# First attention layer of a four-layer decoder kernel: from single tiles to pairs of tiles, with value products behind the scores

## The chip, the cores and the metric

One core of one Trainium2 chip runs the whole kernel. The metric is device time in microseconds for one execution. The engines are TensorE (PE, with its weight loads as PEld), VectorE (DVE), ScalarE (ACT), GpSimd (POOL) and SyncE (SP), which issues the DMAs. Each engine works through its own instruction list in order; they meet at semaphores. About 1% is what a measurement of this kernel tells from no change.

## What is computed

`x` is 2 x 1024 tokens of 256 numbers, `ctx_768` a context of 2 x 154 rows of 192. Four layers follow each other, each on the normalized x and added to it behind a gate:

```
x = x + tanh(g_xattn[0]) * L0_xattn(layernorm(x), ctx)   # 16 heads of 64, softmax over the 154 keys of x's own batch
x = x + tanh(g_ffn[0])   * L0_ffn(layernorm(x))          # 8 experts, the best 2 of each token
x = x + tanh(g_xattn[1]) * L1_xattn(layernorm(x), ctx)   # 8 heads of 128, softmax over all 308 keys
x = x + tanh(g_ffn[1])   * L1_ffn(layernorm(x))          # three coupling cycles
# attention: q = x@Wq, k = ctx@Wk, v = ctx@Wv, p = softmax(q k^T * scale), out = (p v)@Wo + bo
```

## The kernel before, in words

The 2048 tokens are 16 tiles of 128 (`NT`), the inner width of 1024 is 8 chunks of 128 (`NC`). In the first attention layer a step (`s`, 64 in all) is two chunks of one tile, that is four heads: `g` in 0..3 counts the steps of a tile, `r` is the parity of the tile. A step consists of

- scores (`pe_scores`, L491): two float32 products of 128x308, into one of two halves of four PSUM banks;
- row maxima (`row_max`, DVE, L847), four exponentials with their sums (`exponentials`, ACT, L1108), reciprocals (L853), and the division of the probabilities on POOL (L1262 and L1263) into one of two `normed` buffers;
- five transposes of the probabilities (`pe_probsT`, L509), copied to SBUF by ACT (L1090) and DVE (L864);
- six float32 value products of 128x128 (`pe_pv`, L517) into `o_ps`, one bank, copied as a high part by ACT (L1100) and a remainder by DVE (L870).

Beside these, each tile has its transposed x (L496), 16 float32 products for q (`pe_q`, L502, half at g=1 and half at g=2), and 8 split products for the output (`pe_out`, through `pe_split` at L483 to L485; a split product is high*high, high*low and low*high in fp32r). The order is written out by hand in `emit` (L543): in step s PE does scores of s+1, transposes of s-1, the x or q or output part, then value products of s-2. ACT (L1122) and DVE (L878) have their own written orders. In the profile a float32 product is two MATMUL records, a split product three, a transpose one.

The second attention layer (`pe_pairs`, L656; `act_pairs`, L1155; `dve_pairs`, L947) works on pairs of tiles: a step is two chunks of one tile, group g two chunks of both tiles, n in 0..7 counts the steps of a pair, and all its products but the transposes are split products. Its q, value and output products have 256 columns. In each step PE does scores of n+1, transposes of n-1, a further part (q at n=0, 1, 6, 7; a half of the output at n=2 to 5), and value products last (L699 to L758). The value products of a group go into the two halves of the one bank `o_ps`: the second half at even n, the first half of the next group at odd n, and the odd ones wait for `o2_sb` (L694), that is until ACT (`o_high`, L1175) and DVE (`o_rest`, L990) have emptied the bank. In ACT's list of step n (L1195 to L1208) stand: high part of the transposed probabilities of n-1 (L1170), exponentials of n+1, a high part of q or x, and at even n `o_high` as the last.

Before the loops, PE computes keys and values from the context (`pe_kv`, L388), DVE stores them (`dve_kv`), and POOL has zeroed their buffers (L2173, L2174). All of the first layer's weights and the expert weights `W2` are loaded at the start. `W2` is split into high and low parts, one of 16 pieces per tile, on ACT (L1143) and DVE (L875). Between the first attention layer and the experts stands the routing (`dve_routing`, L1369): normalization of all tiles, the logits in four groups of four tiles (PE waits at t=8 and t=12 for `either_ready`, L1339), ranks, the token list (`token_of`, L1443), and then the gathers of the experts' rows by POOL. The loads of the second layer's `Wk1` and `Wv1` come at half of the first layer, and `ctx_shifted`, from which its keys are computed, is made inside the first layer's loop (L910 to L921).

Of the kernel before, what the change touches and what calls it, by code (L numbers as in the profile page):

```python
# [26 lines left out]
class Attention:  # L27
# [3 lines left out]
    def __init__(self, index, heads_per_step, keys, remainder_width, scale, bodies):  # L31
# [10 lines left out]
        self.batches = 2 if keys == 154 else 1  # L42


def flamingo(nc, t_in, out):
# [15 lines left out]
                   [(0, 1, True, 0, 0, 0), (1, 3, False, 0, 0, 0), (3, 4, True, 0, 0, 1),  # L61
# [14 lines left out]
    with ExitStack() as ctx:  # L76
# [25 lines left out]
        xT = sb("xT", [P, 2, DK, P])  # L102
# [11 lines left out]
        def split_parts(offset, **shapes):  # L114
            with ExitStack() as place:
                if offset:
                    place.enter_context(nc.sbuf_tensor("before_" + "_".join(shapes), [P, offset], F32))
                return [place.enter_context(nc.sbuf_tensor(n, shape, F32R)) for n, shape in shapes.items()]

        W1_SIZE = E * DK * H2  # L120
# [10 lines left out]
                                     for part in (W2_low, W2_high)]  # L131
        w1_region = sb("W1", [P, W1_SIZE])
# [22 lines left out]
        oT0_high, = split_parts(A_SIZE - 2 * NC * P, oT0_high=[P, 2, NC, P])  # L155
        reg_a = Region("region_a", A_SIZE)
        K0 = reg_a.part(2 * NC * 308, "p (b c n) -> p b c n", b=2, c=NC)
        V = reg_a.part(2 * NC * 3 * P, "p (b c i n) -> p b c i n", b=2, c=NC, i=3)
        probs = reg_a.part(2 * 640, "p (r n) -> p r n", r=2)
        normed = reg_a.part(2 * 640, "p (r n) -> p r n", r=2)  # L160
        probsT = reg_a.part(2 * 640, "p (r n) -> p r n", r=2)
        q = reg_a.part(2 * NC * P, "p (r c n) -> p r c n", r=2, c=NC)
        oT = reg_a.part(2 * NC * P, "p (r c n) -> p r c n", r=2, c=NC)

        ctx_rem = oT.rearrange("p r c n -> p (r c n)")[0:CK, 0:4 * P].rearrange("p (k b n) -> p k b n", k=2, b=2)
        ctx_rows = probsT.rearrange("p r n -> p (r n)")[:, 0:3 * DC].rearrange("p (r d) -> p r d", r=3)
# [46 lines left out]
        oT0_low, = split_parts(6 * INNER, oT0_low=[P, 2, NC, P])  # L213
# [102 lines left out]
        owner_cmp = xT.ap().rearrange("p r k n -> p (r k n)")[0:1, 0:SLOTS * E].rearrange("p (s e) -> p s e", s=SLOTS)  # L316
# [17 lines left out]

        def finals(eng, *names_counts):

            for name, count in names_counts:
                eng.wait_ge(sem(name), count)


        def load_keys_values(eng, layer):
            for w, dst, name in (("Wk", (Wk, Wk1)[layer], "wk_in0"), ("Wv", (Wv, Wv1)[layer], "wv_in0")):
                src = t_in[f"L{layer}_xattn_{w}"].rearrange("(k p) n -> p k n", p=CK)
                eng.dma_start(dst, src).then_inc(sem("kv_in1" if layer else name), 16)
# [12 lines left out]
        def kv_units():  # L357
            units = [("k", c, 0) for c in range(NC)]
            units += [("v", b, half) for b in range(2) for half in range(2)]
            units += [("r", b, half) for b in range(2) for half in range(2)]  # L360
            return units
# [7 lines left out]
        def pe_kv(pe, kinds):  # L369
            pe.wait_ge(sem("wk_in0"), 16)  # L370
            for n, (kind, a, half) in enumerate(kv_units()):
# [5 lines left out]
                if n >= (4 if n < NC else NC + 3):  # L377
                    pe.wait_ge(sem("kv_sb"), n - (3 if n < NC else 2))
                bank = kv_bank(n)
# [10 lines left out]

        def dve_kv(dve, L, kinds):
            for n, (kind, a, half) in enumerate(kv_units()):
                if kind not in kinds:
                    continue
                dve.wait_ge(sem("kv_ps"), n + 1)
                bank = kv_bank(n)
                if kind == "k":

                    for i in range(2):
                        rows = slice(64 * i, 64 * i + 64)  # L400
                        last = dve.tensor_scalar_mul(K0[rows, :, a, i * NKEY:(i + 1) * NKEY],
                                                     bank[rows, 0:KEYS].rearrange("p (b n) -> p b n", b=2), L.scale)
                elif kind == "v":
                    for i in range(2):
                        last = dve.tensor_copy(
                            V[:, a, half * 4:half * 4 + 4, i, i * 64:(i + 1) * 64],
                            bank.rearrange("p (c i n) -> p c i n", c=4, i=2)[:, :, i, :])
                else:

                    for j in range(L.hs):  # L410
# [536 lines left out]
        def dve_pairs(dve):  # L947
# [50 lines left out]
            for n in range(4):  # L998
                part_low(n)
# [1271 lines left out]
```

## Time and profile before

| | us |
|---|---|
| three runs | 979.82, 985.66, 988.70 |
| their median | 985.66 |
| the profiled execution's own time | 976.58 |
| its span, from first to last instruction | 974.8 |
| PE busy in the span | 911.2 |
| the first attention layer's loop, from its first scores to its last output product | 49.7 to 343.0 |
| the same of the second attention layer | about 640 to 880 |

The profile is one execution. Busy times are unions of the records of an engine. A matmul's record is longer than its place in the stream, since matmuls overlap: the step from one start to the next is its cost, and the chain of waits shows those steps. PEclk is the granted TensorE clock as a share of 2.4 GHz.

### The profile page before, as it was taken

What the parts mean: (1) busy time and instruction counts of PE and PEld (TensorE: products, weight loads), DVE (VectorE), ACT (ScalarE), POOL (GpSimd) and SP (SyncE); (2) the same over time, 40 slices, a digit from 0 to 9 for tenths busy, and PEclk for the clock granted to TensorE, in tenths of its full rate; (3) what the DMA queues carried; (4) which work ended last, traced back from release to release, by engine and by line L of the source; (5) the groups of instructions that cost most, each with busy time, mean ns of one, the idle gap of its engine ahead of it and who ended that gap; (6) DMA issues with size and microseconds to landing.
All of it is one profiled execution on the core that took longest, in us unless ns stands there. A gap on an engine that the chain in (4) does not pass through costs nothing.

```text
span 974.8 us, 20573 instructions
## 1 busy us (share of the span) xinstructions
PE 911.2 (93%) x6805; PEld 829.2 (85%) x6806; DVE 565.4 (58%) x1380; ACT 474.9 (49%) x1475; POOL 354.4 (36%) x494
## 2 busy tenths in 40 slices
PE   5899999999999888999999992799999999999996
PEld 3589999999999775999999992699999999987653
DVE  7654554554554475433433435677777777657456
ACT  0255555555555333344344344365565556652555
POOL 6153433333333203222222224665665544444000
PEclk9999999999999989999999997799999999999998
DMA  9400000020000054777777761200000000000002
GB/s 271 156 1 1 1 0 1 2 65 2 1 0 1 1 173 148 266 263 258 242 253 261 239 201 44 68 17 18 22 12 17 16 12 1 1 1 1 1 1 87
DMA packets 37568, 76.16 MB, mean 78 GB/s; under 512 B 5165, under 2 KB 23841, under 8 KB 37377
## 3 DMA queue, kind: packets, MB, share of 16 engines
q1 hardware_dynamic: 34097, 66.03, 20.6%
q0 software_dynamic: 3408, 9.31, 2.9%
q8 instruction: 37, 0.61, 0.3%
q14 instruction: 26, 0.21, 0.1%
HBM read 66.02 MB, written 9.31 MB: 77 GB/s over the span
## 4 chain that ended last, share of the span: by engine, by line
PE 85%; DVE 6%; issue 3%; POOL 2%; DMA 2%; ACT 2%; DVEq 0%; SPq 0%; POOLq 0%; ACTq 0%
PE banks L1543 14%; PE banks L483 11%; PE banks L485 11%; PE banks L484 11%; PE banks L517 9%; PE banks L491 7%; PE banks L502 6%; PE banks L509 3%; PE banks L632 3%; PE banks L1808 2%; PE banks L388 2%; PE banks L1813 1%; PE banks L1819 1%; PE banks L1801 1%; POOL W L1232 1%
## 5 line engine op out<-in xcount | busy, mean ns | idle before, releaser
L1543 PE MATMUL banks<-region_b,region_a 128*128 128x128 f32 x1248 | 147.5, 277 | 1.2 <-ACT region_b L1578 1.2
L1543 PEld LDWEIGHTS banks<-region_b,region_a 128*128 128x128 f32 x1248 | 144.4, 194 | 1.6 <-issue 0.9
L1108 ACT ACTIVATE region_a<-banks,negmax 128x154 f32<-128x154 f32 x256 | 96.0, 388 | 90.6 <-DVE negmax L847 89.4
L1262 POOL TENSOR_TENSOR region_a<-region_a,recip 128x512 f32<-128x512 f32 x64 | 66.5, 1040 | 176.3 <-DVE recip L853 176.3
L1297 POOL TENSOR_TENSOR region_a<-region_a,recip 128x640 f32<-128x640 f32 x64 | 80.2, 1253 | 104.1 <-DVE recip L979 103.8
L1633 DVE SCALAR_TENSOR_TENSOR region_b<-banks,region_a,region_b 128x128 f32<-128x128 f32 x156 | 43.9, 344 | 109.9 <-PE banks L1543 96.1
L517 PE MATMUL banks<-region_a 128*128 128x128 f32 x768 | 96.6, 275 | 1.9 <-DVE oT_low L870 1.8
L517 PEld LDWEIGHTS banks<-region_a 128*128 128x128 f32 x768 | 91.0, 192 | 2.9 <-issue 2.2
L491 PE MATMUL banks<-region_a 128*128 128x308 f32 x256 | 76.8, 423 | 0.0
L483 PE MATMUL banks<-Wo_high,oT_high 128*128 128x256 f32 x256 | 75.8, 296 | 0.9 <-DVE oT_low L870 0.9
L1170 ACT CAST pT_high<-banks 128x640 fp32r<-128x640 f32 x64 | 44.4, 694 | 65.6 <-PE banks L632 64.9
L1585 ACT ACTIVATE region_b<-banks,region_a 128x128 f32<-128x128 f32 x156 | 44.5, 368 | 58.7 <-PE banks L1543 58.6
L484 PE MATMUL banks<-Wo_low,oT_high 128*128 128x256 f32 x256 | 72.2, 282 | 0.0
L1181 ACT ACTIVATE region_a<-banks,negmax 128x308 f32<-128x308 f32 x128 | 65.2, 516 | 14.3 <-DVE negmax L974 13.3
L485 PE MATMUL banks<-Wo_high,oT_low 128*128 128x256 f32 x256 | 72.1, 281 | 0.0
L502 PE MATMUL banks<-xT,region_b 128*128 128x128 f32 x512 | 64.0, 279 | 1.2 <-ACT region_a L1094 0.7
L502 PEld LDWEIGHTS banks<-xT,region_b 128*128 128x128 f32 x512 | 61.1, 196 | 1.6 <-ACT region_a L1094 0.9
L870 DVE TENSOR_TENSOR oT_low<-banks,oT_high 128x256 fp32r<-128x256 f32 x64 | 27.1, 424 | 60.3 <-ACT oT_high L1100 60.3
L984 DVE TENSOR_TENSOR pT_low<-banks,pT_high 128x640 fp32r<-128x640 f32 x64 | 52.6, 823 | 14.6 <-ACT pT_high L1170 13.5
L847 DVE TENSOR_REDUCE negmax<-banks 128x4 f32<-128x616 f32 x64 | 51.0, 796 | 13.2 <-PE banks L491 13.0
L974 DVE TENSOR_REDUCE negmax<-banks 128x2 f32<-128x616 f32 x64 | 50.4, 788 | 12.7 <-PE banks L485 11.3
L483 PE MATMUL banks<-pT_high,V_high 128*128 128x256 f32 x192 | 54.7, 285 | 1.8 <-DVE oT_low L990 1.8
(268 smaller groups left out, 2406.8 us busy)
## 6 DMA issues: line engine op xcount, KB each, us to landing
region_a<-in_L_ffn_W SPq DMA_DIRECT2D x39, 1024.0 KB, 5.1
y_slots<-region_b SPq DMA_DIRECT2D x39, 128.0 KB
W<-in_L_ffn_W SPq DMA_DIRECT2D x1, 4096.0 KB, 17.3
xn_rows<-region_b SPq DMA_DIRECT2D x1, 2048.0 KB, 8.4
out<-x SPq DMA_DIRECT2D x8, 256.0 KB, 2.2
x<-in_x SPq DMA_DIRECT2D x1, 1536.0 KB, 12.8
region_b<-in_L_xattn_Wq SPq DMA_DIRECT2D x1, 1024.0 KB, 11.5
region_b<-in_L_xattn_Wo SPq DMA_DIRECT2D x1, 1024.0 KB, 14.1
```

Of the source, the lines that this page charges most:

```text
L483: pe.matmul(o, left[0], right[0], start=start, stop=False)
L484: pe.matmul(o, left[0], right[1], start=False, stop=False)
L485: return pe.matmul(o, left[1], right[0], start=False, stop=stop)
L491: mm = pe.matmul(o, q[:, r, c, :], K0[:, b, c, :], start=True, stop=True)
L502: mm = pe.matmul(misc_ps[:, c * P:(c + 1) * P], Wq[:, k, (4 * half + c) * P:(4 * half + c + 1) * P], xT[:, r, k, :], start=(k == 0), stop= ...
L517: mm = pe.matmul(o_ps[:, u * P:(u + 1) * P], V[:, b, 2 * g + u, i, :], probsT[:, g % 2, m * P:(m + 1) * P], start=(i == 0), stop=(i == 2))
L984: dve.tensor_tensor(pT_low[:, n // 2 % 2, :, at], probsT_ps[:, 0:640].rearrange("p (m n) -> p m n", m=5), pT_high[:, n // 2 % 2, :, at].bi ...
L1108: e = act.activation(pr[:, j, 0:L.keys], scores[:, g % 2, u, i * L.keys:(i + 1) * L.keys], ACT.Exp, bias=negmax[:, g % 2, j:j + 1], accum_ ...
L1181: e = act.activation(probs1[:, n % 2, u, 12 * u:12 * u + KEYS], scores[:, n % 2, u, 0:KEYS], ACT.Exp, bias=negmax[:, n % 2, u:u + 1], accu ...
L1262: pool.tensor_tensor(whole, pr[:, :, 0:split], rc.broadcast_to([P, L.hs, split]), ALU.mult)
L1297: pool.tensor_tensor(probs1[:, n % 2], probs1[:, n % 2], rc, ALU.mult).then_inc(sem("p_norm"), 1)
L1543: mm = pe.matmul(banks[:, 2 * r + part, m * P:(m + 1) * P], W1[r][:, k, cols], xgT[:, r, k, :], start=(k == 0), stop=(k == DK - 1))
```

## The change

The first attention layer is now done by the functions of the second (`pe_pairs`, `act_pairs`, `dve_pairs` take the layer as an argument) and by `pool_first`.

- q and the value products become split products of 256 columns: 12 matmul records for each group of q, 9 for each half of a group of values. The scores stay float32, two products of 128x308 from `q0`.
- The order in a step of the first layer: scores, value products, transposes, further part. Two steps differ: n=4 keeps the value products last, and at n=7 the scores come behind the transposes.
- ACT's list of a step is that of the second layer; DVE's too, without what belongs to the second layer alone. `normed` is one buffer.
- Keys and values: ACT writes zeros and high parts, DVE the other half of the keys and the low parts of the values; order of the units v, r, v, r. `Wq` is split at the start (ACT, then POOL).
- `W2` is loaded at half of the layer; 11 of its 16 pieces are split inside the last pairs, 5 at the end: ACT right behind its last `o_high`, DVE in the routing ahead of `token_of`. `Wk1` is loaded behind `W2`, `Wv1` behind the last value products. `ctx_shifted` is made in the routing, between the normalizations and the logits.

```diff
+        def pe_pair_scores(pe, L, n, b):
...
+                c, o = 2 * g + u, scores[:, n % 2, u, 0:KEYS]
+                if L is L0:
+                    mm = pe.matmul(o, q0[:, c, rows], K0[:, b, c, :], start=True, stop=True)
...
+        def pe_pair_pv(pe, L, g, u, b):
...
+                if L is L0:
+                    m = 2 * u + i if i < 2 else 4
+                    cols = slice(64 * i, 64 * i + P) if i < 2 else slice(192, 192 + P)
+                    left = V0[b][0][:, c, cols], V0[b][1][:, c, cols]
...
                 def values(n):
                     s = 8 * i + n
                     if n % 2 == 1 and not (first and n == 1):
-                        pe.wait_ge(sem("pt2_low"), s - 1)
+                        pe.wait_ge(sem("pt2_low"), s0 + s - 1)
                         if not (first and n == 3):
                             pe.wait_ge(sem("o2_sb"), group + n // 2 - 1)
-                        pe_pair_pv(pe, (n // 2 - 1) % 4, 0)
+                        if first and n == 3 and L is L0:
+                            pe.wait_ge(sem("kv_sb"), KV0)
+                        pe_pair_pv(pe, L, (n // 2 - 1) % 4, 0, before if n < 3 else batch)
                     if n % 2 == 0 and not (first and n in (0, 2)):
-                        pe_pair_pv(pe, (n // 2 - 2) % 4, 1)
...
+                for n in range(8):
+                    if n < 7:
+                        next_scores(n)
+                    if L is L0 and n != 4:
+                        values(n)
+                    transposes(n)
+                    if n == 7:
+                        next_scores(n)
+                    further(n)
+                    if L is L1 or n == 4:
+                        values(n)
+                    if n == 5 and not last:
+                        next_x()
+
...
+                dve.wait_ge(sem("k_zero"), 1)
+                dve_kv(dve, L, "k")
+                dve.wait_ge(sem("rstd_in"), 1)
+                dve_normalize(dve, 0, xn)
+                dve_normalize(dve, 1, xn_odd0)
...
+                row_max(0, 0)
+                dve_kv(dve, L, "vr")
+                dve.wait_ge(sem("rstd_in"), 2)
...
+                if L is L0 and not (isinstance(s, int) and s < 2):
+                    act.wait_ge(sem("p_norm"), s - 1)
...
+            def W2_high_piece(piece):
+                act.copy(tile_of(W2_high_part, piece), tile_of(W2, piece)).then_inc(sem("W2_high"), 1)
+
+            def first_layer():
+                act.wait_ge(sem("eps_ready"), 1)
+                zero = zero_eps[:, 0:1]
+                act.copy(K0.rearrange("p b c n -> p (b c n)"), zero.broadcast_to([P, 2 * NC * KEYS])).then_inc(sem("k_zero"), 1)
+                for high, low in V0:
+                    for part in (high, low):
+                        act.copy(part[:, :, 64:128], zero.unsqueeze(2).broadcast_to([P, NC, 64]))
+                        z = act.copy(part[:, :, 192:320], zero.unsqueeze(2).broadcast_to([P, NC, P]))
+                z.then_inc(sem("v_pads"), 1)
...
+                act_kv(act, L, "k")
...
+                act.copy(Wq0_high[:], Wq).then_inc(sem("Wq0_high"), 1)
+                x_high(1)
+                pair_q_high(1, 0)
+                act.wait_ge(sem("pads_zero"), 1)
+                exponentials(0, 0)
+                pair_q_high(2, 1)
+                act.wait_ge(sem("v_pads"), 1)
+                act_kv(act, L, "vr")
+                act.wait_ge(sem("kv_ps"), NC)
+                act.wait_ge(sem("wo_in0"), 16)
+                act.copy(Wo0_high[:], Wo).then_inc(sem("Wo_high"), 1)
...
                     if n % 2 == 0 and not (first and n in (0, 2)):
                         o_high((n // 2 - 2) % 4, 4 * i + n // 2 - 2)
...
+                    if L is L0 and batch == 1 and not isinstance(i, int) and n in (1, 3, 5):
+                        act.wait_ge(sem("w2_in"), 16)
+                        W2_high_piece(3 * i + n // 2 - 5)
+                    if L is L0 and last and 1 < n < 7:
+                        W2_high_piece(n + 3)
+
+            pair_bodies(act, L, emit)
+            if L is L0:
+                probsT_high(7, STEPS - 1)
+                o_high(2, GROUPS - 2)
+                o_high(3, GROUPS - 1)
+                for piece in range(5):
+                    W2_high_piece(piece)
+                return
...
+                    pool.wait_ge(sem("recip_ready"), s + 1)
+                    if not (first and n == 0):
+                        pool.wait_ge(sem("pt_ps"), s)
...
+                    if first and n in (1, 2):
+                        pool.wait_ge(sem("Wo_high"), 1)
+                        pool.wait_ge(sem("kv_ps"), KV0)
+                        part = slice((n - 1) * NC // 2, n * NC // 2)
+                        pool.tensor_tensor(Wo0_low[:, part], Wo[:, part], Wo0_high[:, part].bitcast(F32),
+                                           ALU.subtract).then_inc(sem("Wo_split"), 1)
...
+            pool.wait_ge(sem("Wq0_high"), 1)
+            for k in range(DK):
+                pool.tensor_tensor(Wq0_low[:, k], Wq[:, k], Wq0_high[:, k].bitcast(F32), ALU.subtract)\
+                    .then_inc(sem("Wq0_split"), 1)
...
+            dve.wait_ge(sem("o2_ps"), GROUPS)
+            dve.tensor_reduce(ctx_sum, ctxT[:, :, :], AX.X, ALU.add).then_inc(sem("ctx_sum"), 1)
+            dve.wait_ge(sem("ctx_sum"), 1)
+            rest = KEYS - 2 * P
+            for to, first, keys in ((0, 2 * P, rest), (rest, 0, KEYS)):
+                shifted = dve.scalar_tensor_tensor(ctx_shifted[:, :, to:to + keys],
+                                                   ctx_sum.unsqueeze(2).broadcast_to([CK, 2, keys]),
+                                                   -1.0 / (3 * KEYS), ctxT[:, :, first:first + keys], ALU.mult, ALU.add)
+            shifted.then_inc(sem("ctx_shifted"), 1)
+
...
+            for piece in range(5):
+                W2_rest(dve, piece, 12 + piece)
             dve.wait_ge(sem("token_ps"), 1)
             dve.tensor_copy(token_of[:], banks[:, 6, 0:SLOTS]).then_inc(sem("token_ready"), 1)
...
+            sp.wait_ge(sem("o2_ps"), GROUPS // 2)
             sp.dma_start(W2.rearrange("p t n -> p (t n)").rearrange("p (e k n) -> p e k n", e=E, k=HK),
                          t_in["L0_ffn_W2"].rearrange("e (k p) n -> p e k n", p=P)).then_inc(sem("w2_in"), 16)
-            sp.wait_ge(sem("o_ps"), STEPS // 2)
-            load_keys_values(sp, 1)
+            load_keys_or_values(sp, 1, 0)
+            sp.wait_ge(sem("o2_ps"), GROUPS)
+            load_keys_or_values(sp, 1, 1)
```

## Rows read from the trace of the kernel before

**Rows 1.** The page, busy time and share of the span of each engine.

```profile
PE 911.2 (93%) x6805; PEld 829.2 (85%) x6806; DVE 565.4 (58%) x1380; ACT 474.9 (49%) x1475; POOL 354.4 (36%) x494
```

**Rows 2.** Stretches: us, busy of PE, PEld, DVE, ACT, POOL, then PEclk, DMA share, GB/s.

```profile
60.00:325.00 265.00, 264.62 (x2041) 244.88 (x2040) 142.03 (x305) 147.50 (x644) 99.78 (x156) 1.00 0.03 7
...
20.00:40.00 20.00, 15.75 (x65) 10.61 (x63) 13.60 (x43) 6.40 (x20) 2.61 (x3) 0.91 0.85 261
```

**Rows 3.** Chain of waits in the first layer, 84 to 104: start, us, what.

```profile
84.69 1.79 PE banks L502 x16
86.47 1.34 PE banks L517 x12
87.81 1.04 PE banks L491 x4
88.85 0.55 PE banks L509 x5
...
94.11 0.12 PE banks L483
...
96.98 1.34 PE banks L517 x12
...
99.90 0.22 PE banks L496 x2
...
103.05 1.00 PE banks L502 x9
```

**Rows 4.** First layer in order of time: start, us, engine, line, operation [idle <-releaser].

```profile
204.66 0.39 ACT L1108 ACTIVATE region_a<-banks,negmax 128x154 f32<-128x154 f32 x1 [1.56 <-DVE negmax L847]
...
206.13 0.28 ACT L1090 COPY region_a<-banks 128x128 f32<-128x128 f32 x1
```

**Rows 5.** Second layer in order of time, same columns.

```profile
701.36 0.69 ACT L1170 CAST pT_high<-banks 128x640 fp32r<-128x640 f32 x1 [0.80 <-PE banks L632]
...
702.09 0.52 ACT L1181 ACTIVATE region_a<-banks,negmax 128x308 f32<-128x308 f32 x1
...
708.80 0.71 PE L632 MATMUL banks<-ident,region_a 128*128 128x128 f32 x5
709.00 0.58 ACT L1175 CAST oT_high<-banks 128x512 fp32r<-128x512 f32 x1 [0.47 <-PE banks L485]
...
709.55 0.70 ACT L1170 CAST pT_high<-banks 128x640 fp32r<-128x640 f32 x1
...
709.62 0.69 DVE L990 TENSOR_TENSOR oT_low<-banks,oT_high 128x512 fp32r<-128x512 f32 x1 [0.36 <-ACT oT_high L1175]
```

**Rows 6.** Second layer: end of an output, first x transpose of two successive pairs.

```profile
703.56 0.47 DVE L936 SCALAR_TENSOR_TENSOR x<-banks,gates,x_biased 128x256 f32 x1
...
704.15 0.32 PE L609 MATMUL banks<-ident,xn 128*128 128x128 f32 x1 [0.34 <-DVE x L936]
...
736.54 0.32 PE L609 MATMUL banks<-ident,xn 128*128 128x128 f32 x1 [0.34 <-DVE x L936]
```

**Rows 7.** The start: ACT, POOL and PE in order of time.

```profile
36.98 1.93 ACT L1120 CAST Wo_high<-region_b 128x2048 fp32r<-128x2048 f32 x1
...
48.03 2.34 POOL L1270 TENSOR_TENSOR Wo_low<-region_b,Wo_high 128x1024 fp32r<-128x1024 f32 x1 [4.60 <-PE banks L388]
...
17.43 4.41 PE L388 MATMUL banks<-ctxT,region_b 96*128 96x308 f32 x16 [0.21 <-DVE region_a L401]
...
25.86 3.50 PE L502 MATMUL banks<-xT,region_b 128*128 128x128 f32 x16 [0.55 <-ACT xT L1086]
...
49.73 1.20 PE L491 MATMUL banks<-region_a 128*128 128x308 f32 x4
```

**Rows 8.** The end of the layer on PE; the context sum and the token list on DVE.

```profile
343.76 0.27 PE L1324 MATMUL banks<-ident,region_b 64*128 64x64 f32 x1 [0.58 <-DVE x L936]
...
L912 DVE TENSOR_REDUCE region_a<-ctxT x1: 782/782/782, 214.7 to 214.7; 96x2 f32<-96x616 f32 x1
...
378.33 0.20 DVE L1443 CAST token_of<-banks 128x39 uint32<-128x39 f32 x1 [0.54 <-PE banks L1355]
```

More of the change, by code:

```diff
@@ L394, in dve_kv @@
                     continue
-                dve.wait_ge(sem("kv_ps"), n + 1)
                 bank = kv_bank(n)
                 if kind == "k":
[L399 to L402, printed above, removed]
+                    dve.wait_ge(sem("kv_ps"), n + 1)
@@ new lines, in dve_kv, with act_kv @@
+                last.then_inc(sem("kv_sb"), 1)
+        def act_kv(act, L, kinds):
+            for n, (kind, a, half) in enumerate(kv_units()):
+                if kind not in kinds:
+                    continue
+                bank = kv_bank(n)
+                act.wait_ge(sem("kv_ps"), n + 1)
+                if kind == "k":
+                    last = act.activation(head_keys(a, 1), keys_of(bank, 1), ACT.Copy, scale=L.scale)
+                elif kind == "v":
+                    last = act.copy(whole_values(V0[a][0], half), bank.rearrange("p (c i n) -> p c i n", c=4, i=2))
+                else:
+                    for j in range(4):
+                        last = act.copy(rest_values(V0[a][0], half, j), rest_bank(bank, j))
+                last.then_inc(sem("kv_high"), 1)
@@ L726, in emit @@
[L726 to L738 removed]
+                        pe_pair_pv(pe, L, (n // 2 - 2) % 4, 1, before if n < 3 else batch)
@@ L1013, in emit @@
+            def emit(i, first, last, before=None, batch=None, after=None):
                 for n in range(8):
                     s, t, r, g = 8 * i + n, 2 * i + n // 4, n // 4, n % 4
-                    mixing = not isinstance(t, int) or t + 4 < NT
+                    mixing = L is L1 and (not isinstance(t, int) or t + 4 < NT)
                     if g == 2 and mixing:
@@ new lines, in second_layer @@
+            def second_layer():
+                act.wait_ge(sem("ey_ps"), SLOTS)
+                for raw, high, low, c in L1_PARTS:
+                    act.copy(high[:, c:c + 4], raw[:, c:c + 4]).then_inc(sem("l1_high"), 1)
+                x_high(1)
+                pair_q_high(1, 0)
+                act.wait_ge(sem("pads_zero"), 2)
+                exponentials(0, 0)
+                pair_q_high(2, 1)
+            if L is L0:
+                first_layer()
+            else:
+                second_layer()
@@ L1195, in emit @@
+            def emit(i, first, last, before=None, batch=None, after=None):
                 for n in range(8):
```

787 lines of the change are left out of this document (289 added, 498 removed).

## The prediction, made blind

> **What bounds the kernel now.** I read the page first: PE is busy 93% of the span, no other engine over 58% [rows 1]. Then the stretches: in the first layer's steady part, 60 to 325, PE is busy 264.6 of 265 us at a granted clock of 1.00, which is 2.4 GHz, while ACT, DVE and POOL are busy 147, 142 and 100 [rows 2]. So before the change this layer is PE's own stream and nothing else. The chain of waits gives the cost of each part of the stream as the step from one start to the next: 16 q records 1.79, 12 value records 1.34, 4 score records 1.04, 5 transposes 0.55, one output record 0.12 (24 of them from 94.11 to 96.98, 2.87, so 0.119 each), 2 x transposes 0.22 [rows 3]. The period of a tile is 103.05 - 84.69 = 18.36, and the parts make it up: 4 x 1.04 + 4 x 0.55 + 2 x 1.79 + 4 x 1.34 + 2.87 + 0.22 = 18.4. A pair of tiles costs 36.7.
>
> **The change, PE's stream.** For a pair, after the change:
> - scores and transposes stay: 8 x 1.04 + 8 x 0.55 = 12.7;
> - q: 4 groups of 12 split records of 256 columns, and output: 4 halves of 12, by the output record's 0.119 (same form, same columns): 8 x 1.43 = 11.4 (q was 4 x 1.79 = 7.2 and is now 5.7);
> - values: 8 times 9 records, 8 x 1.07 = 8.6 (was 8 x 1.34 = 10.7);
> - x: 0.44.
> Sum 33.1. If PE stayed without a gap, a pair would gain 3.6.
>
> The Trainium skill, "TensorE: Matmul & The Clock Gate", section "Back-to-back issue gap", gives 2.4 GHz columns plus 2.5 ns, 109 ns for 256 columns. By it the 120 q and value records of a pair would be 1.2 us cheaper, some 9 us over the layer. The rows say 119, and the sum goes by them.
>
> **The new order.** In the first layer PE now does scores, values, transposes, further part; the lists of ACT and DVE are the second layer's, where the values come last. Look at an odd step's values. They go into the bank that the even step before has just filled, so they wait for `o2_sb`: for ACT's `o_high`, the last entry of ACT's even step, and DVE's `o_rest` behind it. Ahead of `o_high` in the same list stand the high part of the transposed probabilities and the four exponentials. That high part needs the transposes of this step, and these are now issued behind the even values, not ahead of them. So from the end of the even values (time 0):
> - the transposes start at 0, ACT's cast follows their start by 0.75 (708.80 to 709.55) and holds ACT for 0.73 (701.36 to 702.09) [rows 5]: 1.48;
> - four exponentials, 204.66 to 206.13, 1.47 [rows 4]: 2.95. Their maxima are long there, since the scores were issued ahead of the values;
> - at n=0 and n=6 a cast of q, 0.55 (709.00 to 709.55, same size) [rows 5]: 3.50;
> - `o_high`, and DVE begins 0.62 later and takes 0.69 [rows 5]; PE starts about 0.1 behind DVE (703.56 + 0.47 = 704.03, then 704.15) [rows 6]. So the odd values can start at 2.95 + 1.41 = 4.36, or 4.91 at n=0 and n=6.
>
> What PE has to do meanwhile: transposes 0.55, further part 1.43, scores 1.04, together 3.02. Behind n=6 it has no scores (at n=7 these come later), so 1.98. Behind n=4, whose values stay last, it has only the scores, 1.04, while the bank is free at 0.20 + 0.62 + 0.69 + 0.1 = 1.61, ACT's exponentials being done. PE therefore stands for 1.9 at n=1, 1.3 at n=3, 0.6 at n=5 and 2.9 at n=7.
>
> One wait more: at n=5 the x transposes now come directly behind the output's second half and need DVE's addition. In the second layer the values stand between, and even so PE waits 0.34 [rows 6]. Here DVE is first busy with the remainder of the probabilities (transposes' start + 0.75 + 0.73, then 0.8) and one statistic (0.4), so its addition ends 0.5 later, at 3.2; the output ends at 0.55 + 1.43 = 1.98. About 1.2.
>
> Stalls 1.9 + 1.3 + 0.6 + 2.9 + 1.2 = 7.9; a pair takes 33.1 + 7.9 = 41.0 against 36.7. The exponentials and casts were hidden before, and they have no cover left. The second layer, with the same lists but the values last, needs 736.54 - 704.15 = 32.39 for a pair, so the lists themselves cost little in that order [rows 6].
>
> **The whole layer.**
> - The start. PE's first loop scores stood at 49.73 [rows 7]. New ahead of them: ACT writes the zeros (4928 columns of keys and 6144 of pads; at the rate of 1.93 for 2048 about 10.5 us, done at 13, while PE's key units run to 21.8 as before, 17.43 + 4.41). Then PE waits for the split of Wq: behind the keys ACT needs 1.93 and POOL 2 x 2.34, with the gaps to about 29.3, where its first q stood at 25.86 [rows 7]. It wins this back on fewer q records ahead of the first scores; the 14 us of value units follow as before. I take 0; with ACT at half that rate it is +5, with DVE's copies freed of POOL's long memsets at best -3.
> - First pair: a tile began at 98.32 (96.98 + 1.34) [rows 3], the one before it at 79.96 by the period; that was the third, so the first pair took 30.2. Now 8 scores, 7 transposes, 4 groups of q, 5 values, x are 23.7, with stalls of 0.8 (n=3), 2.0 (POOL's two splits of Wo, 2.34 each, ahead of the fourth division), 1.7, 0.7, 2.9 and 0.4 (q copy): 32, so +2.
> - Six pairs: 6 x 4.3 = +26.
> - Last pair and tail. Before: from 79.96 + 12 x 18.36 = 300.3 to 343.0, 42.7. After: 7 scores, 9 transposes, 11 halves of values, 2 groups of q, 4 output halves and two whole outputs are 7.3 + 5.0 + 11.8 + 8.6 + 5.7 = 38.4; stalls 1.9, 1.3, 0.6, then 3.8 at n=7 (nothing but 0.55 of transposes covers 4.36), 1.9 for the remainder of the last but one, 1.6 for the last bank: 11.1. Together 49.5, +7.
> - The routing. `ctx_shifted` now lies between the normalizations and the logits: one reduction of 0.78 [rows 8] and two more passes over the same tile, about 1.7, and PE's logits hang on DVE at t=8 and t=12, so +1.7. Five remainders of W2 (0.69 each by the 512-column row, overlapping, so about 3.2) stand ahead of `token_of`, which waited 0.5 for PE [rows 8]: +2.8. Bounds 0 (all hidden) and 6. The load of `Wv1` is issued behind the last values; two outputs and the addition, 6.4 us, lie between that and its use, and PE's next part began 0.6 behind the addition [rows 8]: I take it as hidden, +3 at worst. The late load of W2 has half a layer before it is read: hidden.
>
> Sum: 0 + 2 + 26 + 7 + 4.5 = +39.5, I take +39. On the profiled execution that is 976.6 + 39 = 1015.6. The median of the runs is 9.1 above that execution, so 985.7 + 39 = 1024.7; I say 1024. Its own range: stalls of 6 to 9 in a pair (8 x 1.5 = 12 down, 9 up), the start (-3 to +5) and the routing (-4.5 to +4.5), not all at once: 1009 to 1036.
>
> **The rivals.**
> - *PE stays the bound* (the other side). The values' wait is met in time because ACT runs ahead, and a pair costs PE's 33.1. For it: before, PE never stood, with ACT busy only 147 of 265 us [rows 2], and the second layer has the same lists and hardly a gap [rows 6]. Against it: ACT's order, not its load, makes the wait. It decides where the bank is free within 3.0 us of the even values; the rows say 4.4 to 4.9. Time: 985.7 - 8 x 3.6 + 4.5 = 961.
> - *Half a cover.* The exponentials are out before the even values end (if ACT's cast did not have to wait for this step's transposes), so three waits are shorter by up to 1.47, 4.4 in a pair: 36.6 a pair, no gain and no loss in the layer, 985.7 + 4.5 = 990. Against it: the list in the diff has the cast first.
> - *The clock.* The granted clock was 0.91 in 20 to 40, where PE was busy 15.8 of 20 [rows 2], so part of that stretch ran at 1.2 GHz of its two levels. Now PE stands up to 2.9 us in every pair and is busy about 81%. If the clock falls behind the longest stall, the values, transposes and scores that follow, 2.65 us, take double: 8 x 2.65 = 21 more, 1045. Behind the long idle time there 16 q records took 3.50 against 1.79 [rows 3, 7]. Against it: the layer's own gaps are short, and the one of 0.34 that returns in each pair of the second layer cost it nothing [rows 6]; gaps of 2 to 3 us in dense work the trace does not show. [...]
>
> **How the numbers follow.** Forecast 72%; PE stays the bound 9%; half a cover 8%; the clock 11%. About 1% either way is what a measurement of this kernel tells from no change. Faster by over 1%: 0.09. Within 1%: half a cover, 0.08. Slower: the rest, 0.83. The range takes in the forecast's own and the clock rival: 1004 to 1046, which leaves out the first two, 17%, and little more.
>
> **What the profile would show.** Right: a pair's period of about 41 on PE; idle PE before the value products (`pe_split` with V0 and p0T) released by DVE's `o_rest`, 32 times, some 50 us in all; before the x transposes about 1.2 seven times, released by the addition; scores still 1.04 a step; clock 1.00. Wrong step by step: if PE's records of 256 columns are further apart than 0.119; if `o_high` starts right behind the even values; if the first scores of the loop are not near 50; if the token list is not 4 to 5 us later relative to the layer's end. A period of 33 would make the whole prediction wrong.

## The result, and the profile after

The change costs 4.1%: 1023.9 us (median of 4 runs, 1021.6 to 1026.8) against 982.7 beside it (4 runs, 979.2 to 988.7), ratio 1.041 with the interval 1.035 to 1.048. The forecast was +39 and 1024; measured were +41.2 and 1023.9. The profiled execution of the changed kernel took 1021.62 us, its span is 1019.9 us; against the span of before, 974.8, that is +45.1.

First the page of the changed kernel, busy time and share of the span (before: [rows 1]):

```profile
PE 899.3 (88%) x6485; PEld 807.0 (79%) x6486; DVE 559.8 (55%) x1328; ACT 519.8 (51%) x1473; POOL 350.3 (34%) x494
```

PE has 320 records and 12 us less to do, and the span is 45 us longer: so the time is idle time of PE. Two stretches, the first inside the first layer, the second over its end and into the routing (us, busy PE, PEld, DVE, ACT, POOL, PEclk, DMA share, GB/s; before: [rows 2]), then what PE waited for in the stretch 85 to 325 (us in total, times, longest):

```profile
100.00:330.00 230.00, 192.66 (x1373) 172.43 (x1374) 110.34 (x214) 126.07 (x457) 78.66 (x124) 1.00 0.07 23
330.00:400.00 70.00, 57.90 (x396) 51.60 (x394) 37.31 (x120) 34.06 (x107) 17.26 (x28) 0.92 0.18 54
```

```profile
PE banks L524 <- DVE o0T_low L833: 31.6, 23, 2.6
PE banks L531 <- DVE x L773: 5.8, 6, 1.0
```

PE, which had stood for 0.4 us in 265, now stands for 37.3 in 230. No other engine is near its limit, and two releasers stand behind all of the idle time. (Line numbers are now those of the changed kernel: L524 to L526 are the three products of a split product, L531 the transposes of x, L550 the scores, L559 the transposes of the probabilities, L833 is `o_rest`.) Over the whole layer the first of the two waits sums to 46.4 us in 31 times.

The period, and one of these waits with its chain, in order of time (start, us, engine, line, operation, [idle before <-releaser]), and in a fence of their own the x transposes of two successive pairs:

```profile
156.69 0.71 PE L559 MATMUL banks<-ident,region_a 128*128 128x128 f32 x5
157.16 0.36 PE L524 MATMUL banks<-xT_high,Wq_high 128*128 128x256 f32 x1
157.44 0.70 ACT L986 CAST p0T_high<-banks 128x640 fp32r<-128x640 f32 x1 [2.07 <-PE banks L559]
158.03 0.39 ACT L1004 ACTIVATE region_a<-banks,negmax 128x154 f32<-128x154 f32 x1
...
158.55 0.28 PE L526 MATMUL banks<-xT_high,Wq_low 128*128 128x256 f32 x1
...
159.49 0.60 ACT L978 COPY region_a<-banks 128x512 f32<-128x512 f32 x1
159.96 0.63 ACT L991 CAST o0T_high<-banks 128x512 fp32r<-128x512 f32 x1
160.62 0.69 DVE L833 TENSOR_TENSOR o0T_low<-banks,o0T_high 128x512 fp32r<-128x512 f32 x1 [1.54 <-ACT o0T_high L991]
161.46 0.35 PE L524 MATMUL banks<-p0T_high,V_high 128*128 128x256 f32 x1 [2.63 <-DVE o0T_low L833]
```

```profile
154.09 0.33 PE L531 MATMUL banks<-ident,xn 128*128 128x128 f32 x1 [0.94 <-DVE x L773]
...
195.06 0.33 PE L531 MATMUL banks<-ident,xn 128*128 128x128 f32 x1 [0.94 <-DVE x L773]
```

This is the longest wait of a pair, at n = 7, as the forecast built it. The even values end at 156.69, where the transposes start; ACT's cast follows 0.75 later, then come the four exponentials and the copy of q, and only then `o_high` (L991), `o_rest` (L833) and, at 161.46, the odd values: 4.77 us, of which PE can fill 1.98 (its last q record starts at 158.55, and the next could start at 158.67). The forecast had 4.91 and 2.9 of standing. From 154.09 to 195.06 a pair takes 40.97. Of the five other distances between such rows the first is 41.43 and four are 40.9 to 41.0.

### The profile page after: what moved, and what is told of

Its sections match the earlier page's. It is cut to its first block, busy times and chain, and to the rows that moved or that the text cites. A ratio compares the mean times of both kernels' runs of the same rounds, so it can differ in the third digit from the quotient of the medians.

```text
span 1019.9 us, 19673 instructions
## 1 busy us (share of the span) xinstructions
PE 899.3 (88%) x6485; PEld 807.0 (79%) x6486; DVE 559.8 (55%) x1328; ACT 519.8 (51%) x1473; POOL 350.3 (34%) x494
## 4 chain that ended last, share of the span: by engine, by line
PE 74%; DVE 9%; ACT 8%; issue 3%; POOL 3%; DMA 2%; DVEq 0%; SPq 0%; ACTq 0%; POOLq 0%
PE banks L1426 14%; PE banks L524 14%; PE banks L526 13%; PE banks L525 13%; PE banks L559 7%; ACT region_a L1004 4%; PE banks L550 4%; PE banks L414 3%; PE banks L1691 2%; DVE o0T_low L833 2%; ACT o0T_high L991 2%; PE banks L1702 1%; PE banks L1696 1%; PE banks L1684 1%; POOL W L1102 1%
## 5 line engine op out<-in xcount | busy, mean ns | idle before, releaser
L1004 ACT ACTIVATE region_a<-banks,negmax 128x154 f32<-128x154 f32 (+1 forms) x384 | 161.5, 436 | 27.2 <-DVE negmax L816 26.4
L816 DVE TENSOR_REDUCE negmax<-banks 128x4 f32<-128x616 f32 (+1 forms) x128 | 100.4, 784 | 39.3 <-PE banks L550 25.7
L524 PE MATMUL banks<-p0T_high,V_high 128*128 128x256 f32 x192 | 62.4, 325 | 47.2 <-DVE o0T_low L833 46.4
L559 PE MATMUL banks<-ident,region_a 128*128 128x128 f32 x640 | 92.2, 275 | 6.2 <-POOL region_a L1168 2.3
L826 DVE TENSOR_TENSOR p0T_low<-banks,p0T_high 128x640 fp32r<-128x640 f32 x64 | 52.7, 823 | 79.3 <-ACT p0T_high L986 79.3
L524 PE MATMUL banks<-xT_high,Wq_high 128*128 128x256 f32 x256 | 80.2, 313 | 9.5 <-POOL Wq_low L1149 4.7
L524 PEld LDWEIGHTS banks<-p0T_high,V_high 128*128 128x128 f32 x192 | 36.9, 192 | 61.1 <-issue 52.6
L559 PEld LDWEIGHTS banks<-ident,region_a 128*128 128x128 f32 x640 | 75.6, 142 | 10.4 <-POOL region_a L1129 4.5
L1004 ACT ACTIVATION_READ_ACCUMULATOR region_a<-banks,negmax 128x1 f32 x384 | 79.8, 208 | 0.0
L550 PE MATMUL banks<-region_a 128*128 128x308 f32 x256 | 78.1, 427 | 0.8 <-ACT region_a L978 0.8
L526 PE MATMUL banks<-xT_high,Wq_low 128*128 128x256 f32 x256 | 73.5, 287 | 0.0
L525 PE MATMUL banks<-xT_low,Wq_high 128*128 128x256 f32 x256 | 73.5, 287 | 0.0
L524 PEld LDWEIGHTS banks<-xT_high,Wq_high 128*128 128x128 f32 x256 | 50.1, 196 | 13.7 <-POOL Wq_low L1149 5.1
```

The source lines that it names most:

```text
L524: pe.matmul(o, left[0], right[0], start=start, stop=False)
L525: pe.matmul(o, left[0], right[1], start=False, stop=False)
L526: return pe.matmul(o, left[1], right[0], start=False, stop=stop)
L550: mm = pe.matmul(o, q0[:, c, rows], K0[:, b, c, :], start=True, stop=True)
L559: mm = pe.transpose(probsT_ps[:, m * P:(m + 1) * P], row[:, m * P:(m + 1) * P], ident[:])
L816: dve.tensor_reduce(into, source, AX.X, ALU.max, negate=True).then_inc(sem("bias_ready"), 1)
```

## The experiments

Eight kernels, in two lots of four on one chip each; the kernel before took 980.2 us beside the first lot and 981.3 beside the second. In what follows "a pair" is the distance of the x transposes of two successive pairs of tiles in the first layer.

**Values last.** The new arithmetic and tiling stay; the first layer's value products go where the second layer has them.

```diff
                 for n in range(8):
                     if n < 7:
                         next_scores(n)
-                    if L is L0 and n != 4:
-                        values(n)
                     transposes(n)
                     if n == 7:
                         next_scores(n)
                     further(n)
-                    if L is L1 or n == 4:
-                        values(n)
+                    values(n)
```

> The changed kernel with one edit: in the first layer the value products stand last in every step, as in the second layer. My theory (the order makes the wait: ACT's copy of the bank stands behind a cast that waits for this step's transposes, and behind the exponentials) says that the waits for o_rest at n=1, 3, 5 and 7 go, that the x transposes wait some 0.2 to 0.6 us, and that a pair falls from 41.0 to 33.1 to 33.6 us. Six full pairs give 46, first and last pair some 8 together: 1023.9 - 54 = 970 us (964 to 978), under the kernel before. The rival (split products on pairs have simply more to evacuate, the order is a side matter) keeps a pair at 37 us or more: 995 us or more.

Measured: 967.5 us (964.0 to 970.7), ratio to before 0.984 (0.979 to 0.990). The stretch 100 to 325, what PE waited for from 85 to 325, and two successive x transposes:

```profile
100.00:325.00 225.00, 220.11 (x1606) 202.13 (x1605) 129.86 (x251) 151.40 (x534) 92.09 (x146) 0.99 0.09 26
```

```profile
PE banks L524 <- DVE o0T_low L830: 2.6, 2, 1.5
PE banks L559 <- POOL region_a L1126: 1.2, 1, 1.2
PE banks L559 <- DVE p0T_low L823: 0.7, 1, 0.7
PE banks L531 <- DVE x L770: 0.4, 2, 0.2
```

```profile
105.55 0.33 PE L531 MATMUL banks<-ident,xn 128*128 128x128 f32 x1
...
138.90 0.33 PE L531 MATMUL banks<-ident,xn 128*128 128x128 f32 x1
```

A pair takes 33.35 (the six distances are 33.3 to 33.7) and PE stands 4.9 us in all. So the change without its new order is a gain of 1.6%, and the place of one group of products turns it into a loss of 4.1%. The distance also measures the first term of the forecast, PE's stream of 33.1, almost without waits.

**Transposes first.** The transposes are exchanged with the values; the further part still comes behind the values. At n = 7 the scores, which follow the transposes, come ahead of the values too.

```diff
-                    if L is L0 and n != 4:
-                        values(n)
                     transposes(n)
                     if n == 7:
                         next_scores(n)
+                    if L is L0 and n != 4:
+                        values(n)
                     further(n)
```

> The changed kernel with one edit: scores, transposes, values, further part; only the transposes are exchanged with the values (n=4 stays as it is, at n=7 values stand behind the scores). My theory says that ACT's cast and exponentials now run under the value products: bank free at about 2.7 us behind the even values, PE has 1.43 + 1.04 + 0.55 = 3.0 us for it, so the waits at n=1, 3 and 7 shrink to 0 to 0.6 and a pair to 35 us, -6 x 6 and -8 at the ends: 980 us (972 to 990). The rival (it is the values ahead of the further part, that is, two value halves too close to each other, whatever the transposes do) leaves more than 5 us of waits in a pair: 1010 us or more.

Measured: 979.4 us (978.2 to 980.3), ratio 0.998 (0.996 to 1.000). PE's waits from 85 to 325, and two successive x transposes:

```profile
PE banks L531 <- DVE x L773: 3.8, 6, 0.8
PE banks L524 <- DVE o0T_low L833: 3.3, 7, 1.1
```

```profile
138.82 0.33 PE L531 MATMUL banks<-ident,xn 128*128 128x128 f32 x1 [0.58 <-DVE x L773]
...
174.22 0.33 PE L531 MATMUL banks<-ident,xn 128*128 128x128 f32 x1 [0.58 <-DVE x L773]
```

A pair takes 35.40: 5.6 of the 7.6 us that separate the change from "values last" hang on the transposes standing behind the values, though they are only 0.55 us of work. They release ACT's list. Exchanged, that list starts 1.1 us sooner (the nine records of half a group of values), and the values themselves fill the wait for it. Up to 1.0 of the 5.6 belongs to the scores at n = 7, which now fill a part of that wait as well; no run tells the two apart.

**`o_high` ahead.** PE's order is that of the change; ACT's list is altered at the three steps where a wait of over 1 us follows.

```diff
                         probsT_high((n - 1) % 8, s - 1)
+                    if L is L0 and n in (0, 2, 6) and not (first and n in (0, 2)):
+                        o_high((n // 2 - 2) % 4, 4 * i + n // 2 - 2)
                     if not (last and n == 7):
                         exponentials((n + 1) % 8, s + 1)
...
-                    if n % 2 == 0 and not (first and n in (0, 2)):
+                    if n % 2 == 0 and (L is L1 or n == 4) and not (first and n in (0, 2)):
```

> The changed kernel, PE's order untouched, one edit in ACT's list of the first layer: at n=0, 2 and 6 the copy of the bank (o_high) stands ahead of the four exponentials instead of at the end. My theory says that this takes the exponentials' 1.47 us (and 0.55 of a q cast at n=0 and 6) out of the wait: bank free at 0.75 + 0.73 + 1.41 = 2.9 us, so no wait at n=1 and n=3, about 0.9 at n=7, 0.5 at n=5 and 0.9 ahead of the x transposes as now. A pair 36.0 to 36.5 us, the time 1023.9 - 6 x 4.8 - 8 = 987 us (980 to 997). The rival (what holds the bank is the transposes' cast and the semaphores, not the exponentials) says that less than 2 us of a pair go: 1010 us or more.

Measured: 989.3 us (987.4 to 990.6), ratio 1.009 (1.006 to 1.011). Its waits from 85 to 325:

```profile
PE banks L524 <- DVE o0T_low L833: 8.8, 13, 1.0
PE banks L531 <- DVE x L773: 5.8, 6, 1.0
```

The waits at n = 1 and n = 3 are gone, that at n = 7 shows 0.98 in place of 2.63, those that the edit doesn't touch (0.45 at n = 5, 0.94 before the x transposes) are to the hundredth what they were, and a pair takes 36.45, 4.5 less. PE's order and all the work are those of the change, so this shows that the wait is for the place of an entry in ACT's list and not for PE's products or for engine time.

**A longer wait.** The clock rival: it had a chance of 11% and did not come about in the middle pairs, where PEclk stays 1.00 behind a wait of 2.63. To see whether a longer wait would bring it down, seven small copies into tiles that are not in use yet stand ahead of `o_high` at n = 6 in the six middle pairs.

```diff
+                    if L is L0 and n == 6 and not (first or last):
+                        for idle in (logits, either, totals, upto, place, place_i, chosen[:, 0]):
+                            act.copy(idle[:, :, :], zero_eps[:, 0:1].unsqueeze(2).broadcast_to([P, NT, E])).then_inc(sem("filled"), 1)
+                        act.wait_ge(sem("filled"), 7 * i)
```

> The changed kernel with seven small copies of zeros (128 columns each, some 1.1 us with the wait for the last) ahead of o_high at n=6 in the six middle pairs; they write buffers that are not in use yet. PE's longest wait grows from 2.63 to about 3.7 us. If the granted clock stays, this costs 6 x 1.1 = 7 us: 1031 us. If the clock falls behind a wait of that length, as the records of the last pair suggest (a wait of 3.57 us, then records 0.21 us apart instead of 0.12 for some 7 us), each pair costs 2 to 3 us more: 1043 to 1049 us, with PEclk under 1.00 in the stretch 100 to 330.

Measured: 1044.2 us (1043.7 to 1045.6), ratio 1.064 (1.058 to 1.070), inside the range expected, but with two misses that offset each other: the wait grew to 4.14 and not 3.7, and the clock cost 1.6 a pair and not 2 to 3.

**A middle wait**, the same edit with three copies, in the second lot:

> Three small ScalarE copies instead of seven ahead of the output's high part at n = 6 in the six middle pairs, so the longest wait of a pair is about 3.3 us, between 2.6 (clock stayed) and 4.1 (clock fell in every pair). If the clock stays: +0.65 us a pair, 1028 (1026 to 1031). If it falls as behind the 4.1 us: 1.6 us a pair more, 1037 (1034 to 1041). Between the two if it falls in some pairs.

Measured: 1040.0 us (1036.4 to 1041.4), ratio 1.060 (1.056 to 1.064). With seven copies, the longest wait of a pair and the transposes behind it, in order of time, then the stretches there (PEclk is the third number from the right):

```profile
165.37 0.36 PE L524 MATMUL banks<-p0T_high,V_high 128*128 128x256 f32 x1 [4.14 <-DVE o0T_low L833]
167.18 1.27 PE L559 MATMUL banks<-ident,region_a 128*128 128x128 f32 x5
```

```profile
164.00:166.00 2.00, 0.63 (x4) 0.66 (x5) 0.78 (x2) 0.50 (x1) 0.00 (x0) 0.92 0.01 4
166.00:168.00 2.00, 2.00 (x11) 2.00 (x11) 0.00 (x0) 0.00 (x0) 0.00 (x0) 0.50 0.00 0
168.00:170.00 2.00, 2.00 (x10) 1.59 (x9) 0.10 (x1) 0.69 (x1) 1.41 (x3) 0.73 0.00 0
```

The same two views with three copies:

```profile
163.86 0.55 PE L524 MATMUL banks<-p0T_high,V_high 128*128 128x256 f32 x1 [3.35 <-DVE o0T_low L833]
165.92 1.27 PE L559 MATMUL banks<-ident,region_a 128*128 128x128 f32 x5
```

```profile
162.00:164.00 2.00, 0.14 (x1) 0.17 (x2) 0.77 (x2) 0.96 (x3) 0.00 (x0) 0.61 0.00 0
164.00:166.00 2.00, 2.00 (x10) 2.00 (x11) 0.00 (x0) 0.00 (x0) 0.00 (x0) 0.50 0.01 4
166.00:168.00 2.00, 2.00 (x8) 1.65 (x7) 0.00 (x0) 0.69 (x1) 0.67 (x1) 0.50 0.00 0
168.00:170.00 2.00, 2.00 (x11) 1.64 (x10) 0.72 (x2) 0.00 (x0) 1.92 (x5) 0.68 0.00 0
```

In both the clock falls to 0.50, its level of 1.2 GHz, in every one of the middle pairs: five transposes take 1.27 in place of 0.71. With seven copies a pair takes 44.1, 3.1 over the change's 41.0: 1.5 more wait and 1.6 of clock. With three it takes 44.3 in four of five distances (the first is 43.4): only 0.72 more wait, but 2.6 of clock, as the clock was low before PE started again and stayed so for some 5.4 us of its work instead of 3.4 (the stretches' PEclk added up). In the first of these pairs, with the same wait of 3.35, it fell 1.0 behind PE's start, was low for 3.4, and cost 1.7. So the forecast for the second of these kernels, with 1.6 of clock carried over from the first, was 3 us too low; a longer wait is not dearer by its clock. What sets the moment at which the clock falls, and with it the cost, these runs don't settle.

**Last pair ahead.** In the changed kernel itself there is one longer wait: in the last pair at n = 7, where PE has no q part and only the transposes cover the chain (from 359.93, the end of the even values, to 364.21 are 4.28). In order of time, then the stretches behind it:

```profile
364.21 0.35 PE L524 MATMUL banks<-p0T_high,V_high 128*128 128x256 f32 x1 [3.57 <-DVE o0T_low L833]
...
365.09 0.41 PE L524 MATMUL banks<-p0T_high,V_high 128*128 128x256 f32 x1
365.30 0.41 PE L525 MATMUL banks<-p0T_low,V_high 128*128 128x256 f32 x1
...
365.73 1.27 PE L559 MATMUL banks<-ident,region_a 128*128 128x128 f32 x5
```

```profile
364.00:368.00 4.00, 2.79 (x14) 2.41 (x14) 0.99 (x4) 0.69 (x1) 0.86 (x1) 0.61 0.02 4
368.00:372.00 4.00, 3.15 (x14) 2.96 (x14) 2.60 (x4) 0.77 (x2) 2.38 (x5) 0.54 0.00 0
```

Records that start 0.12 apart elsewhere start 0.21 apart here. The experiment moves `o_high` ahead of the exponentials at this one step:

```diff
                         probsT_high((n - 1) % 8, s - 1)
+                    if L is L0 and n == 6 and last:
+                        o_high(1, 4 * i + 1)
...
-                    if n % 2 == 0 and not (first and n in (0, 2)):
+                    if n % 2 == 0 and not (first and n in (0, 2)) and not (L is L0 and n == 6 and last):
```

> In the last pair alone, at n = 6, ScalarE copies the output's high part ahead of the exponentials instead of behind them. The wait of 3.57 us before the value products at n = 7 shrinks by the 1.5 us of the exponentials to about 2.1. If the lower clock behind that wait was a consequence of it, the clock stays at its full level there and another 2.5 to 3 us come back: 1019.5 (1018 to 1021.5). If the clock falls at the layer's end for another reason (few products in the last pair), only 1.5 us or less come back: 1022.5 (1021.5 to 1024).

Measured: 1019.3 us (1017.8 to 1021.8), ratio 1.040 (1.037 to 1.043). The intervals of this ratio and the change's overlap, so the trace decides, again the wait and then the stretches:

```profile
362.93 0.36 PE L524 MATMUL banks<-p0T_high,V_high 128*128 128x256 f32 x1 [2.39 <-DVE o0T_low L833]
```

```profile
364.00:368.00 4.00, 2.27 (x20) 2.06 (x20) 2.01 (x3) 1.39 (x2) 2.99 (x5) 1.00 0.00 0
368.00:372.00 4.00, 2.51 (x21) 2.33 (x21) 1.60 (x3) 0.58 (x1) 0.98 (x3) 1.00 0.02 4
```

The wait is 1.2 shorter and the clock stays at 1.00. From the last x transposes to the end of the layer are 60.7 us (317.82 to 378.55) against 64.2 (317.92 to 382.09), 3.4 less: 1.2 of wait, 2.3 of clock. That the lower clock came from the length of the wait is not shown by this, for the other kernels have the same stretch. With three copies in the middle pairs, which leave the last pair as it is, the wait is there and the clock stays:

```profile
382.75 0.35 PE L524 MATMUL banks<-p0T_high,V_high 128*128 128x256 f32 x1 [3.57 <-DVE o0T_low L833]
```

```profile
384.00:392.00 8.00, 4.78 (x40) 4.39 (x39) 3.62 (x6) 1.97 (x3) 3.98 (x7) 1.00 0.00 0
```

In the kernel of the next run the same wait of 3.57 is followed by 3.4 us of low clock (363.3 to 366.7) instead of the change's 6.8, and the stretch to the layer's end takes 63.1. With `o_high` ahead the wait here is 2.39, as in this run, and yet the clock is low from 331.1, just before PE starts at 331.31, for 3.4 us. With the values last it is low for 3.4 us from 314.35, where no wait in the 10 us before is over 1.21. So in the last pair the lower clock comes and goes from one execution to another: it costs 2.3 in the change's profile, 1.2 or nothing behind the same wait in others, and what this edit gives for certain is its 1.2 of wait.

**Routing undone.** The value products stay ahead; the five W2 remainders go behind the token list and the `ctx_shifted` block behind the logits' groups.

```diff
-            dve.tensor_reduce(ctx_sum, ctxT[:, :, :], AX.X, ALU.add).then_inc(sem("ctx_sum"), 1)
...
+            dve.tensor_reduce(ctx_sum, ctxT[:, :, :], AX.X, ALU.add).then_inc(sem("ctx_sum"), 1)
...
-            for piece in range(5):
-                W2_rest(dve, piece, 12 + piece)
...
+            for piece in range(5):
+                W2_rest(dve, piece, 12 + piece)
```

> The change's kernel with only its routing edits undone: the five W2 remainders go behind the token list again, and the shifted context rows behind the logits' groups. If the layer's end and the routing are apart as the steps have it, the logits and the token list come about 4.5 us earlier relative to the layer's end (token list 39.7 us behind the last transposes' marker goes back to about 35) and the time falls to about 1019.5 (1017 to 1022). If the W2 remainders were hidden work anyway and the routing's +5.2 us has another cause, the time stays at 1024 (1022 to 1026).

Measured: 1019.5 us (1013.4 to 1022.9), ratio 1.040 (1.036 to 1.043); the median is where it was expected, and its runs spread as wide as the effect. The end of the layer and the token list, in the changed kernel and then in this one:

```profile
382.09 0.28 PE L1195 MATMUL banks<-ident,region_b 64*128 64x64 f32 x1 [0.58 <-DVE x L773]
...
421.76 0.19 DVE L1326 CAST token_of<-banks 128x39 uint32<-128x39 f32 x1
```

```profile
413.94 0.20 DVE L1324 CAST token_of<-banks 128x39 uint32<-128x39 f32 x1 [0.80 <-PE banks L1226]
```

Before, the token list came 34.6 behind the layer's end [rows 8]; with the change it comes 39.7 behind it, and with this part undone 34.1 (the layer ends at 379.87 there). The DVE work ahead of the token list is therefore on the path, 5.6 us of it, and with it gone DVE again waits for PE there (0.80), as it did before (0.54).

**Values last and routing undone**, both edits together.

> The value products behind the scores' remainders in every step (as in the first run) and the routing edits undone together. If the two costs are independent, 967.5 less about 4.5: 963 (960 to 966). If the loads that follow the faster layer (the wait of 6.6 us for gathered rows seen in the first run) set the end there, nothing is gained beyond 967 (965 to 970).

Measured: 961.5 us (957.3 to 964.4), ratio 0.980 (0.977 to 0.984): the fastest of all, and faster than both kernels. Beside "values last" the token list comes 34.1 in place of 41.4 behind the layer's end. Some 1.7 of these 7.3 is the clock: the change has the same instructions there and takes 39.7, with 10.2 us at the lower level against 17.1 in "values last". The wait for the first gathered rows is 6.6 there and 2.2 here; it does not come from the faster layer, as the kernel with seven copies, with a slower layer, has it too (6.6), and the change has 1.7. So, within what these runs tell, the two parts of the change's cost are independent, and what is left of the change, its arithmetic and tiling above all, is worth 2.0%.

## Why the prediction was right

The mechanism was right, and so were its links, as the points below show. That the total came out at 0.1 us from the forecast is luck: the forecast started from 985.7, the median of three runs, where the four beside the change gave 982.7, and its +39 was 2.2 too low by the medians and 6 too low by the profiled executions (1015.6 forecast, 1021.6 measured).

- **What bounds the kernel, and the stream.** PE was the bound, and its stream of 33.1 a pair was right: 33.35 with the values last. The row's 0.119 between records of 256 columns was the right price: they start 0.12 apart here too (ten steps from 157.36 to 158.55). The 109 ns that follow from the formula of the Trainium skill, "TensorE: Matmul & The Clock Gate", "Back-to-back issue gap", are not what this stream shows; the page itself calls the formula that of an isolated matmul, and sets it apart from a stream in which each matmul has its weight load, as here.
- **The stalls.** Forecast 1.9, 1.3, 0.6, 2.9 and 1.2 at n = 1, 3, 5, 7 and before the x transposes. The trace shows 1.59, 1.10, 0.45, 2.63 and 0.94 of idle time, 6.7. Each is 0.15 to 0.3 lower; a good part of that is that the idle time counts from the modelled end of the last record and not from where the next could have started (at n = 7, 4.77 less 1.98 is 2.79). The period has no such blur: 40.97, less the 33.35 of "values last", is 7.6, against 7.9 forecast, and the stream was 0.25 longer than forecast, so that the period of 41.0 came out to the tenth. One term was a little large: cast and exponentials held ACT for 2.05 and not 2.20, so the chain at n = 7 was 4.77 and not 4.91, with a cover of 1.98 as forecast. In the forecast's own range, stalls of 6 would have been 8 x 1.9 = 15 down and not 12; nothing hung on it.
- **The count.** Some 50 us of waits for `o_rest` in 32 times were named as the sign; there are 46.4 in 31; ahead of the x transposes 5.8 in six, where about 1.2 seven times was named.
- **The start** was put at 0: the loop's first scores are at 51.04 against 49.73 [rows 7], +1.3.
- **First pair, last pair and tail**, forecast +9. The end of the layer moved by 382.09 - 343.76 = 38.3. Less 1.3 for the start and 6 x (40.97 - 36.7) = 25.6 for the middle, 11.4 are left. Here a term was missing: the lower clock behind the wait of 3.57, 2.3 us in this execution. The clock was weighed as a rival for every pair or none; here it fell in one, and behind the same wait in another run it did not. Without it 9.1 are left. The first pair and the last were not measured apart.
- **The routing**, forecast +4.5, was +5.1, and undone it gave 5.6 back. The two halves of the term (1.7 and 2.8) were not tested apart. The rest of the path to the end adds 1.7 in the profiled executions (45.1 less 38.3 and 5.1). The traces show where: from the last scores of the second attention layer to the end the change takes 108.1, with the clock at 0.50 from 1003.1 to 1006.6, and the kernel before 106.4, without such a stretch. "Values last", with the same instructions there as the change, has 106.4 again. By these profiles, then, this part is the clock of a single execution and no cost of the change; the medians differ by 41.2.
- **The rivals.** "PE stays the bound" fell with the idle time. Its argument, that ACT has time to spare and the second layer's lists run without gaps, is true and beside the point: "values last" has the same lists and hardly waits. "Half a cover" fell with the chain above: ACT's cast starts 0.75 behind the transposes and the exponentials behind it. The clock: PEclk is 1.00 behind 2.63 in all middle pairs, so it was not the case; the two runs with a longer wait show how near it was. With 0.72 us more of wait in each middle pair the kernel took some 16 us more. The Trainium skill, "TensorE: Matmul & The Clock Gate", "HAM oscillation — how this bites in real kernels", tells of a loop in which waits for DMA of about 3 to 5 us bring the clock down in every turn. The runs with 3.35 and 4.14 agree, in every middle pair; the change's own gaps of 2.63 are shorter than those and cost no clock; behind the 3.57 of the last pair, a single wait and not one of each turn, the clock fell in the profiles of the change, of the routing undone and of the seven copies, and stayed in that of the three copies.

## What to carry to other kernels

When an operation is moved within one engine's list, walk the other engines' lists too: a wait is set by the last entry ahead of its releaser, and by what releases the first entry of that list. Here 0.55 us of transposes behind the values, not the length of the values, set off 4.6 to 5.6 us a pair. A cover is counted in what the engine can still issue between the two ends of such a chain, step by step (3.0 or 2.0 us here against 4.4 to 4.9), and the engines' busy shares say nothing of it. Arithmetic and order are two changes: timed apart, the one was worth 1.6% (2% with the routing undone) and the other cost over 5%.

## What the runs showed of the hardware

- The clock's loss is not ordered by the length of the wait ahead of it: in the middle pairs (profiles of the change, of three and of seven copies) 3.35 us of idle time cost 2.6 us of clock (1.7 in the first of them), 4.14 cost 1.6, and 2.63 nothing. A wait of 3.57 in the last pair was followed by 6.8 us at the lower level in the change's profile, by 3.4 with the routing undone, by 6.8 with seven copies, and by none with three copies.
- The granted clock can be low before the engine starts again (0.61 in the stretch 162 to 164, in which PE was busy 0.14 us), so that all of the next work pays, or fall only after it has started (0.92 in 164 to 166 with the longer wait).
- It can fall without a long wait: with the values last it did at 314.35, where the longest wait of PE in the 10 us before was 1.21.
